# Moving the rounding step of a ternary weight quantisation from ScalarE to POOL

### What is the reference?

```python
def ternary_quant(w):
    scale = jnp.mean(jnp.abs(w)) + EPS
    return jnp.clip(jnp.round(w / scale), -1.0, 1.0) * scale   # in the value
x = _layernorm(x + attn(x))                  # 16 heads, two softmaxes each, 256 tokens
x = _layernorm(x + xattn(x, ctx_2048))       # 16 heads, 512 x 512 scores
wu, wg, wd = (ternary_quant(w) for w in (W_up, W_gate, W_down))   # 512 x 2048 each
x = _layernorm(x + (silu(x @ wu.T) * (x @ wg.T)) @ wd.T)
```

### Which lines change?

POOL now does the multiplication and the addition, as one tensor_scalar instruction, with the same operands and buffers and the same semaphores; ScalarE keeps the quantising step that follows. The step's place in POOL's list is its planned time with no shift (on ScalarE it had a shift of -0.41 turns).

```diff
-        rounded = Signal(sem("rounded"), keys("act", "WR"))
+        rounded = Signal(sem("rounded"), keys("pool", "WR"))
 ...
-                elif kind == "WR":    # in ScalarE's steps
 ...
-                    act.wait_ge(w_in[n % STAGES].sem, w_in[n % STAGES].at(("WD", n)))
-                    act.activation(w_stage[n % STAGES], w_stage[n % STAGES], ACT.Copy, scale=inv_sc[:, w:w + 1], bias=ROUND)\
-                        .then_inc(rounded.sem, 1)
 ...
+                elif kind == "WR":    # in POOL's steps
+
+                    i = s[1]
+                    if i == 0:
+                        pool.wait_ge(scale_done.sem, scale_done.at(("WSC",)))
+                    n = 3 * W_PIECES + i
+                    w = i // W_PIECES
+                    pool.wait_ge(w_in[n % STAGES].sem, w_in[n % STAGES].at(("WD", n)))
+                    pool.tensor_scalar(w_stage[n % STAGES], w_stage[n % STAGES], inv_sc[:, w:w + 1], ROUND, ALU.mult, ALU.add)\
+                        .then_inc(rounded.sem, 1)
```

More of the change, by code:

```diff
@@ L833, in step @@
                         .then_inc(abs_done.sem, 1)
-                elif kind == "WR":
[L836 to L840, removed]
-                    act.wait_ge(w_in[n % STAGES].sem, w_in[n % STAGES].at(("WD", n)))
-                    act.activation(w_stage[n % STAGES], w_stage[n % STAGES], ACT.Copy, scale=inv_sc[:, w:w + 1], bias=ROUND)\
-                        .then_inc(rounded.sem, 1)
                 elif kind == "WQ":
```

### What does the profiler show before the change?

How to read it: one execution, slowest core, us unless ns; L and a number is a source line. 1 busy time by engine, 2 the same in 40 slices (tenths; PEclk the granted TensorE clock), 3 DMA queues, 4 the chain that set the end, 5 groups by cost and what they waited for, 6 DMA issues and landing times.

```text
span 435.6 us, 8238 instructions; the slowest of 8 cores (430.0 to 435.6 us)
## 1 busy us (share of the span) xinstructions
PE 340.2 (78%) x3211; PEld 210.3 (48%) x3211; DVE 306.1 (70%) x532; ACT 248.2 (57%) x437; POOL 223.1 (51%) x132
## 2 busy tenths in 40 slices
PE   0964696859685575758798688689999889989994
PEld 0822385635452342433363343346666665468841
DVE  2639959786979989787887676886777640666642
ACT  4544387776746461744697799758675465024410
POOL 9500556566554680684587589647544469100000
PEclk9995599998997887778688788788888889999998
DMA  8894668729724407121132846621000000000001
GB/s 226 255 231 123 241 194 165 247 79 241 234 85 108 87 0 121 54 94 48 50 99 40 183 141 109 159 53 48 2 2 2 2 2 2 26 26 1 2 2 48
DMA packets 18567, 41.74 MB, mean 96 GB/s; under 512 B 3424, under 2 KB 9696, under 8 KB 18144
## 3 DMA queue, kind: packets, MB, share of 16 engines
q1 hardware_dynamic: 18528, 41.20, 36.1%
HBM read 33.72 MB, written 1.05 MB: 80 GB/s over the span
## 4 chain that ended last, share of the span: by engine, by line
PE 34%; DVE 15%; ACT 8%; issue 6%; DMA 4%; SPq 1%; POOL 1%; POOLq 0%; ACTq 0%; DVEq 0%
PE ps_f L785 8%; DVE mcol L1155 5%; ACT area_prob L910 4%; PE ps_s L712 4%; PE ps_a L785 3%; PE ps_v L743 3%; PE ps_a L688 3%; PE ps_f L610 3%; DMA area_ops<-mrow 3%; PE ps_s L785 2%; PE ps_f L801 2%; PE ps_s L801 2%; ACT area_act L842 1%; PE ps_a L801 1%; DMA area_ops<-qk_h 1%
## 5 line engine op out<-in xcount | busy, mean ns | idle before, releaser
L976 POOL TENSOR_TENSOR area_prob<-area_prob 128x1024 f16<-128x1024 f32 x96 | 186.7, 1957 | 88.6 <-ACT area_prob L910 87.5
L910 ACT ACTIVATE area_prob<-ps_s 128x512 f32<-128x512 f32 x192 | 110.0, 622 | 28.1 <-PE ps_s L707 15.9
L1155 DVE TENSOR_REDUCE mcol<-ps_a 128x1 f32<-128x512 f32 x128 | 83.3, 683 | 15.3 <-PE ps_a L688 14.5
L743 PEld LDWEIGHTS ps_v<-values,area_prob 128*128 128x128 bf16 (+1 forms) x1536 | 57.4, 100 | 31.6 <-issue 15.9
L743 PE MATMUL ps_v<-values,area_prob 128*128 128x33 f16 (+1 forms) x1536 | 59.4, 187 | 8.2 <-ACT sums L922 5.9
L688 PE MATMUL ps_a<-area_ops 126*128 126x512 f16 x128 | 55.7, 446 | 11.0 <-DVE mcol L1155 8.0
L712 PE MATMUL ps_s<-area_ops 128*128 128x512 f16 x128 | 53.8, 442 | 9.0 <-ACT area_prob L910 5.3
L1152 DVE TENSOR_REDUCE mcol<-ps_a 128x2 f32<-128x512 f32 x64 | 41.6, 682 | 9.6 <-PE ps_a L683 9.3
L785 PE MATMUL ps_f<-fx_l,w 128*128 128x256 f16 x144 | 37.9, 302 | 0.0
L785 PE MATMUL ps_f<-fx_h,w 128*128 128x256 f16 x144 | 37.7, 300 | 0.0
L707 PE MATMUL ps_s<-area_ops 128*128 128x256 f16 x128 | 25.1, 303 | 15.0 <-DMA area_ops<-mrow 11.9
(11 more groups left out here) (196 smaller groups left out, 672.2 us busy)
## 6 DMA issues: line engine op xcount, KB each, us to landing
area_act<-in_w_ffn SPq DMA_DIRECT2D x48, 512.0 KB, 4.5
area_ops<-qk_h SPq DMA_DIRECT2D x32, 128.0 KB, 4.9
area_prob<-in_wa SPq DMA_DIRECT2D x4, 512.0 KB, 7.8
area_ops<-qk_l SPq DMA_DIRECT2D x16, 128.0 KB, 5.0
hid<-in_xT SPq DMA_DIRECT2D x2, 512.0 KB, 4.5
area_prob<-in_wa SPq DMA_DIRECT2D x1, 1024.0 KB, 11.9
area_act<-in_wx SPq DMA_DIRECT2D x1, 1024.0 KB, 16.0
hid<-in_ctx_in SPq DMA_DIRECT2D x2, 512.0 KB, 5.9
```

The costliest lines, as they stand in the source:

```text
L743: last = pe.matmul(ps_v[:, r * width:(r + 1) * width], part[:, col:col + P], rhs, start=start, stop=True, skip_group_check=True)
L910: act.activation(prob32[t % N32][:, half * BANK:(half + 1) * BANK], bank(s), ACT.Exp, scale=SCALE)\
L976: pool.tensor_tensor(prob_lo[t % NPL], prob32[t % N32], prob_hi[t % N32], ALU.subtract)\
L1155: dve.tensor_reduce(mcol[:, g, n:n + 1], bank_a(s), AX.X, ALU.max).then_inc(a_free.sem, 1)
```

### How long did it take before?

| | |
|---|---|
| measured time, median of 3 runs (lowest, highest) | 439.27 us (436.05, 442.02) |
| profiled execution: its time; span of the slowest core | 437.44 us; 435.6 us |
| busy over the span: PE, VectorE, ScalarE, POOL | 340.2, 306.1, 248.2, 223.1 us |
| busy from 250 to 270 us: PE, VectorE, ScalarE, POOL | 16.68, 14.00, 20.00, 17.94 us |
| busy from 310 to 330 us: PE, VectorE, ScalarE, POOL | 19.87, 13.92, 13.15, 10.46 us |
| first and last start of the rounding step | 156.7 and 317.5 us |

### What happened to the run time?

New time over old: 1.0165, so slower.

The changed kernel takes 447.37 us (444.11 to 449.07, 4 runs) against 440.12 us (436.05 to 442.02, 4 runs): a ratio of 1.0165, 95% interval 1.0109 to 1.0221. It is slower by about 7 us; whether by more than 2%, the interval leaves open.

The account below looks back on a forecast made before the run. In the full stretch POOL and ScalarE were both taken as full, later the chain of matmul, tanh and VectorE; +4.8, +2, +1 and -2 us summed to +6 us, so 445 us, range 437 to 455.

Parts of the forecast that it names:

- full stretch: 253.09 to 278.94 us, both attentions of the second kind: thirteen POOL subtractions almost back to back, ScalarE without idle time either.
- The price, 1.2 us: One rounding on POOL, one input to read: estimated at 0.95 to 1.9 us, likeliest 1.2 us.
- Work moved from one full engine to another, +4.8 us: 253.09 to 278.94 us: about five roundings add 6.0 us to POOL, less 1.2 us of idle there.
- Earlier stretches give 2 us back: Stretches before 253.09 us, where POOL has idle time and ScalarE gets some back: -2 us.
- The next four subtractions, +2 us: POOL's four subtractions from 290.63 us on, with two roundings among them: about +2 us.
- the reciprocal roots and VectorE, +1 us: Reciprocal roots behind a rounding, and VectorE's two-input operations that stretch beside a busy POOL: +1 us.
- POOL's idle 1.89 us makes the move free: From 298.77 us: POOL idles 1.89 us per 3.78 us turn; matmul, tanh, VectorE form the chain; moved work costs nothing.
- The sum, +6 us: Whole kernel: +4.8, about +2, +1 and -2 us give +6 us, predicted time 445 us.
- The way to the other side: POOL's rounding under 1 us, lag hidden in two turns, ScalarE's five roundings leave the chain: about 434 us.

### Why was the prediction right on the time and wrong on the places?

The main cause of the loss, 440.12 to 447.37 us, is POOL's time: the rounding added 29.3 us to an engine whose pieces the next matmuls wait for. With the rounding cut to an eighth of its columns, at the same places and with the same waits, the kernel took 439.96 us, the time before the change. With 24.4 us of multiply-and-adds put on POOL and nothing taken from ScalarE, it took 448.02 us; with 24.3 us of fills in their place, which read nothing, 443.34 us. So a part of what a load on POOL costs goes with its reading, which can hold up VectorE; how large that part is in the changed kernel is not shown.

What follows counts in turns, from the start of one of POOL's subtractions to that of another, as medians over the cores. Thirteen subtractions from 253.09 us on, the prediction's full stretch, are turns 55 to 67; the four from 290.63 us on are turns 69 to 72. Between them lies the end of the first batch's attention, called the seam, where the engines wait for one another.

- **The price, 1.2 us, was right.** Half of the undisturbed two-input subtraction's 1.9 us was the lower bound and its whole the upper one; a rounding measured 1.219 us on average, 1.12 us when undisturbed. The Trainium skill, in GPSIMD Engine Reference, section Engine selection, says that GpSimd is about half as fast as VectorE on two inputs and near line rate on one. On POOL the trace agrees that the second input costs, 1.12 us against 1.89 us at the same width; no run here has VectorE do the same pieces.
- **Work moved from one full engine to another, +4.8 us in the full stretch: right in kind, too small.** From the start of turn 55 to that of turn 67 it took 30.1 us instead of 23.9, +6.2 us. The prediction counted five roundings in the stretch, and six were in it. Turns 56 to 66, with five of them, went from 19.6 to 24.9 us. Before, ScalarE was busy for all of 19.60 us there and POOL for 18.76 us; five roundings of 1.12 us on top of 18.76 us make 24.4 us, and POOL was busy for 24.43 of 24.80 us.
- **Earlier stretches give 2 us back: wrong, they lost 1.7 us.** POOL had idle time there, and the prediction took it for room. Turns 40 to 52 went from 30.1 to 35.4 us: the idle time was 6.6 us in short waits for exponentials and six roundings took 8.1 us. Of the waits 3.2 us were still there, all ahead of the second rounding; from that one on POOL worked without a gap. Turns 52 to 55, where TensorE had stood 3.9 us for queries to arrive and after the change did not, gave 4.1 us back. Net +1.3 us, and +0.4 us ahead of turn 40.
- **What the seam gives back was left out.** Turns 67 to 69 went from 13.3 to 8.1 us, since a late engine waits less there. With only the middle 13 roundings on POOL, turns 40 to 66 took 71.6 instead of 62.7 us, turns 66 to 70 13.1 instead of 17.5 us, and the kernel 441.08 us, a ratio of 1.0036.
- **The next four subtractions, +2 us, and the reciprocal roots and VectorE, +1 us: the first right in sign, the second not seen.** Turns 69 to 73 went from 8.1 to 9.5 us, +1.4 us, with one rounding among them and not two. At the seam VectorE's addition took 1.13 us, 1.82 us before, and no reciprocal root stood behind a rounding.
- **From the FFN's turns on, POOL's idle 1.89 us makes the move free: wrong.** The 3.78 us turn with 1.89 us of idle time was read on a core whose granted clock was 0.81 there; at 1.00, on core 4, a turn took 3.43 us. ScalarE stood 2.35 us in front of one rounding, and the FFN's tanh stood behind it:

```profile
303.31 1.15 ACT L839 ACTIVATE w<-area_act,round_col 128x1024 fp8e4<-128x1024 f32 x1 [2.35 <-POOL area_act L976]
304.37 0.58 ACT L900 ACTIVATE area_prob<-ps_s 128x512 f32<-128x512 f32 x1
304.84 0.46 ACT L928 ACTIVATE tanh_b<-ps_f,small 128x256 f32<-128x256 f32 x1
```

  These are ScalarE's timeline rows of the changed kernel. TensorE, behind the tanh, ran nothing for 2.26 us, to 306.28 us, and its granted clock then fell: it was 0.50 from 306 to 308 us, the 1.2 GHz level. Turn 73, in three rows of the windows view (the stretch, its length, PE's busy time; third from the end, the granted clock): before on core 4, after on core 4, after on core 3:

```profile
303.01:306.44 3.43, 3.03 (x37) 2.29 (x37) 2.04 (x5) 2.49 (x5) 1.90 (x2) 1.00 0.02 5
305.87:310.77 4.90, 4.49 (x37) 3.07 (x37) 2.05 (x5) 1.46 (x4) 2.99 (x3) 0.65 0.01 3
305.53:308.96 3.43, 3.03 (x37) 2.30 (x37) 2.04 (x5) 1.45 (x4) 3.00 (x2) 1.00 0.02 5
```

  Core 3 had the same wait and kept its clock; the other seven did not, and for them the lower clock behind the wait makes 1.1 to 1.6 us of this stretch. Turns 73 to 80 went from 24.1 to 26.2 us. With the quantising step planned two turns later the wait is gone, and turns 70 to 80 take 30.8 us, against 33.8 with the change and 30.3 before. That run won nothing as a whole (445.77 us), for it lost as much at the seam.
- **The sum, +6 us, came out by cancelling, which is luck.** By turns the medians give +0.4 (28 to 40), +1.3 (40 to 55), +6.2 (55 to 67), -5.3 (67 to 69), +1.4 (69 to 73) and +2.1 (73 to 80): +6.1 us, against 7.25 us between the medians of the timed runs. The forecast had -2 up to turn 55, +4.8, nothing at the seam, +3 and 0.
- **The way to the other side** (POOL under 1 us, its lag hidden in the two turns before a subtraction is used) did not come about: the price was higher, and from the second rounding of turns 40 to 52 on POOL had no idle time in which to catch up.

What stays open: the thirteen roundings of turns 40 to 66 alone cost 0.36%, the other eleven alone 1.03%, the whole 1.65% (1.09 to 2.21). Whether the two parts only add, or POOL's lag at the seam makes them worse together, lies within the intervals. Why one core of eight kept its clock behind the wait is not shown.

### What carries over to other kernels?

Before moving work to an engine with idle time, lay that engine's timeline over the stretch in question: idle time in pieces of 0.4 to 1.8 us between pieces that others wait for is not room, and the engine's busy share (51% here) says nothing. A stretch that gets longer is not yet lost time: go on to the next seam, where the engines wait for one another, and count there; here turns 40 to 66 lost 6.3 us, and the four turns behind them gave 4.2 us back. When moved work hands its result back to the old engine, the place of the handover counts too, but moving it pays only if the freed time isn't taken at the next seam.

### What did the runs show of the hardware?

A two-input VectorE operation can be held up by a whole train of POOL's instructions, and not only by one. With the quantising step planned later, VectorE's addition at the end of the first batch's attention, 0.69 us when undisturbed, took 7.97 us. VectorE's and POOL's timelines on core 4 of that run:

```profile
278.19 7.97 DVE L1209 TENSOR_TENSOR area_act<-sums 128x512 f32<-128x512 f32 x1
286.19 0.69 DVE L1213 TENSOR_TENSOR area_act<-area_act,rec 128x512 f32<-128x512 f32 x1
```

```profile
277.82 1.13 POOL L976 TENSOR_SCALAR area_act<-area_act,small 128x1024 f32<-128x1024 f32 x1
278.90 3.75 POOL L966 TENSOR_TENSOR area_prob<-area_prob 128x1024 f16<-128x1024 f32 x2
282.62 1.13 POOL L976 TENSOR_SCALAR area_act<-area_act,small 128x1024 f32<-128x1024 f32 x1
283.71 1.91 POOL L966 TENSOR_TENSOR area_prob<-area_prob 128x1024 f16<-128x1024 f32 x1
289.32 1.89 POOL L966 TENSOR_TENSOR area_prob<-area_prob 128x1024 f16<-128x1024 f32 x1 [3.71 <-ACT area_prob L900]
```

POOL's train ends at 283.71 + 1.91 = 285.62 us, and the addition 0.54 us later, at 278.19 + 7.97 = 286.16 us: it got in at no end of an instruction within the train. The kernel before shows the same at a smaller size: its addition (1.82 us) ended at 281.77 us, and POOL's train at 281.22 us. Beside a fill of POOL's, which reads nothing, the addition took 0.69 us.

It does not always wait for the end of the train. In the changed kernel the addition ended at 283.43 us, 0.54 us behind the end of one rounding, with POOL's next piece right behind it. With 20 multiply-and-adds put on POOL and nothing taken from ScalarE, it got in behind the third of POOL's pieces, after 5.03 us, and the POOL instruction there took 1.57 instead of 1.12 us. What decides this is not shown.

The Trainium skill, in SBUF — State Buffer, section Who interferes with whom, says that a VectorE instruction with two inputs in SBUF contends with a GpSimd instruction that reads SBUF and not with one that only writes it. The trace agrees: the addition took 0.69 us beside a fill and 5.03 us beside multiply-and-adds. The Trainium skill says on the same page, in section SBUF: two separate sides, that whichever of the two starts first has the shared ports for the whole instruction and that the other fully blocks. The changed kernel's addition, held up over one rounding, agrees; with the quantising step planned later the other was blocked over five in a row of POOL's instructions, and the measurement decides.
